# A two-layer graph convolution with a mixture-of-experts block on one core: the pair-table scatters wait for the degree sums, duplicates are summed by trees, and 56 dense units stand in front of the first gather group

## The chip, the cores and the metric

The kernel runs on one core of one Trainium2 chip. The metric is the device time of one execution in microseconds (us). A core has five engines with instruction streams of their own: TensorE (PE), VectorE (DVE), ScalarE (ACT), GpSimd (POOL) and SyncE (SP). They meet through semaphores. SP's direct DMAs go through a hardware queue (q1), POOL's indirect ones, which read a list of row numbers from SBUF, through a software queue (q0).

## What is computed

The input is a graph of N = 6250 nodes with 256 features and 100,000 weighted edges sorted by destination. Cut to what matters:

```
def gcn_conv(x, src, dst, w, W, b, n):
    xw = x @ W
    deg = segment_sum(w, dst, n)
    dinv = where(deg > 0, rsqrt(deg), 0)
    norm = dinv[src] * w * dinv[dst]
    return segment_sum(xw[src] * norm[:, None], dst, n) + b

def gnn(x):                      # self loops of weight 1 are appended to the edges
    out = relu(gcn_conv(x, ..., W1, b1))
    out = gcn_conv(out, ..., W2, b2)
    return relu(batch_norm(out) + x)

x = x + gnn(layernorm(x))
x = x + moe(layernorm(x))        # 8 experts, 256 -> 512 -> 256, the best 2 of each row
```

## The kernel before

Nodes are 49 tiles of 128. Edges are put on the partitions as 784 columns of 128 (`ET`), and 14 columns (`GT`) make a group, so there are 56 groups (`NG`). A group's destinations lie within a window of 128 nodes that starts at `base`. Each layer sums messages in two ways.

- **Dense.** The first 16 groups (`DG`) go through a table in DRAM, `pair_weights`: for each group and each source node a row of 128 destination weights. The table is 51 MB, in 4 blocks (`NB`) of 4 groups. It is filled with zeros by four DMAs of 12,544 KB (L358, on SP), and then 224 indirect DMAs (L479, on POOL; "scatters" below) put one weight per partition, 128 each, into it. PE then multiplies, for each block and each tile of sources, the feature tile with a 128x512 piece of the table: a "dense unit", of which there are 4 x 49 = 196 in a layer (L1272). SP loads the pieces (L374), seven ahead, and for each block in layer 0 it first waits for that block's 56 scatters (`paired`).
- **Gathered.** The other 40 groups (`GG`) take one indirect DMA for each column, 560 in a layer (L492, on POOL; "gathers" below), from `conv_rows`, the feature table in DRAM. DVE builds a 128x128 selection matrix for each (L908) and PE multiplies them (L1287). POOL gathers two groups ahead of PE.

POOL's stream is in the order written: constants, the 224 scatters, a wait for `conv_rows` (L482), the 560 gathers of layer 0, those of layer 1 and then a batch-norm and expert part. PE's stream has `BEFORE[0]` = 74 dense units, then the 40 gather groups with 4 dense units (`PER_GROUP`) within each until 196 are done. Layer 1 has 0 and 5.

Ahead of all this DVE works through one long stream. A scatter overwrites, so two edges with the same source and destination have to be summed first. DVE lays the first 28,672 edges in 112 rows of 256 with a halo, and for distances 1 to 40, eight at a time in five rounds, compares keys (L781), multiplies with the weights (L783), and takes over the eight distances a maximum of the backward equalities (L784, "this edge was already had") and a sum of the weights (L787). Two last reductions join the five rounds (L789, L790). PE turns the result (L1210), DVE makes cell numbers out of it (L796 to L807, the last increments `cells_set`), and the scatters may start. DVE goes on to the degree sums: it prepares (L810 to L833, among these L829 and L832, which write every sixth bf16 element), builds one-hot matrices for 56 groups (L845) that PE multiplies (L1224), and reduces (L853, which increments `deg_summed`). From the degrees come `dinv` and the scale `sc`, then the first feature tiles in `X` and their store in `conv_rows` (L381).

Of the kernel before, what the change touches and what calls it, by code (L numbers as in the profile page):

```python
# [7 lines left out]
BF16 = mybir.dt.bfloat16  # L8
ALU = mybir.AluOpType
ACT = mybir.ActivationFunctionType  # L10
AX_X = mybir.AxisListType.X

P = 128
CH = 7
GT = 14
# [4 lines left out]
RW = 256  # L20
HALO = 48
MAXIN = 40
# [28 lines left out]
def gnn_ffn(nc, x, src, dst, edge_weight, g_W1, g_b1, g_W2, g_b2, g_gamma, g_beta,  # L51
            gate_w, gate_b, e_W1, e_b1, e_W2, e_b2, out):
    N, D = x.shape
    E = src.shape[0]
    NX, _, H = e_W1.shape
    KC = D // P
    HC = H // P
# [17 lines left out]
    DT = DG * GT  # L75
    DR = DT * P // RW
# [4 lines left out]
    RH = HALO + RW + HALO  # L81
# [7 lines left out]
    with ExitStack() as ctx:  # L89
        def sb(name, cols, dt=F32):  # L90
            return ctx.enter_context(nc.sbuf_tensor(name, [P, cols], dt))

        def sem(name):
            return ctx.enter_context(nc.semaphore(name))
# [3 lines left out]
        arena = sb("arena", NX * (KC * H + HC * D))  # L98
# [7 lines left out]
        at = 2 * GT * D  # L106
        G = arena[:, 0:at]
        S = arena[:, at:at + 2 * GT * P]
        eqw = arena[:, at:at + 8 * RW]
        parts = arena[:, at + 8 * RW:at + (8 + MAXIN // 8) * RW]  # L110
        assert (8 + MAXIN // 8) * RW <= 2 * GT * P
        at += 2 * GT * P
        A_in = arena[:, at:at + ASLOTS * BW]
        rows_at = at + ASLOTS * BW
# [11 lines left out]
        at = 0  # L126
        def early(cols, dt=F32):
            nonlocal at
            n = cols if dt == F32 else cols // 2
            at += n  # L130
            return ACC[:, at - n:at].bitcast(dt) if dt != F32 else ACC[:, at - n:at]
# [9 lines left out]
        tile_col = early(2)  # L141
        tile_i = early(NG).bitcast(I32)
        tile_f = early(2 * NG)
        eq8 = early(8 * (HALO + RW))
        had = early(MAXIN // 8 * RW)
        assert at <= KC * NP

        at = 0
# [22 lines left out]
        at = ffn_at  # L171
# [45 lines left out]
        def bank(b, cols, n=1):  # L217
            return psum[:, b:b + n, :].rearrange("p b f -> p (b f)")[:, 0:cols]
# [12 lines left out]
        lob_ready, deg_summed, deg_spread, deg_turned = [sem(n) for n in ("lob_ready", "deg_summed", "deg_spread", "deg_turned")]  # L231
# [3 lines left out]
        pairs_summed, pairs_turned, cells_set = sem("pairs_summed"), sem("pairs_turned"), sem("cells_set")  # L235
# [30 lines left out]
        LOADS = 9  # L266
        ROW_LOADS = 8
        Q = NT
        BEFORE = (74, 0)
        PER_GROUP = (4, 5)  # L270

        def units_of(layer):
            

            n, plan = BEFORE[layer], []
            for g in range(GG):
# [8 lines left out]
        def sliding(row, at, n, step, width):  # L285
            a = row[:, at:at + 1]
            return bass.AP(a.tensor, a.offset, [a.ap[0], [step, n], [1, width]])
# [29 lines left out]
        with nc.Block() as block:  # L317
# [119 lines left out]
            def _(pool):  # L437
                chain = Chain(pool, pool_chain)
# [33 lines left out]
                general = pool.value_load(flag_i[0:1, 0:1], min_val=0, max_val=1)  # L472
                with pool.If(general == 0):
                    pool.wait_ge(cells_set, 1)
                    for t in range(DT):
                        b = t // (BG * GT)
                        if t % (BG * GT) == 0:
                            pool.wait_ge(filled[b], 16)
                        pool.indirect_dma_start(pairs, bass.IndirectOffsetOnAxis(cell_i[:, t:t + 1], 0),  # L479
                                                cell_w[:, t:t + 1], None).then_inc(paired[b], 16)  # L480
                pool.wait_ge(src_ready, 1)
                pool.wait_ge(sc_set, 1)  # L482
                for layer in range(2):
                    for n in range(2):
                        pool.wait_ge(y_stored[n], 16 * SLOT_CH[n] * (layer + 1))
                    with pool.If(general == 0):
                        for k in range(GG):
                            if k >= 2:
                                pool.wait_ge(summed, GG * layer + k - 1)
                            for j in range(GT):  # L490
                                n, t = k % 2 * GT + j, (DG + k) * GT + j
# [219 lines left out]
            def _(dve):  # L711
                chain, gen_chain, chain_fast = [Chain(dve, x) for x in (dve_chain, sem_gen_chain, fast_chain)]
                v = nc.vector
# [34 lines left out]


                dve.wait_ge(ld_rows, 16 * ROW_LOADS)  # L750
                seen, first = eq8[0:DR, 0:RH], eq8[0:DR, RH:2 * RH]
                v.tensor_copy(seen, src_h[0:DR, :])
                chain(v.tensor_copy(first, dst_h[0:DR, :]))
                chain(v.scalar_tensor_tensor(out=key_h[0:DR, :], in0=first, scalar=float(KEY), in1=seen,
# [19 lines left out]
                SPAN = HALO + RW  # L774
                same = eq8[0:DR, :].rearrange("p (d i) -> p d i", d=8)
                wsame = eqw[0:DR, :].rearrange("p (d i) -> p d i", d=8)
                key, wrow = key_h[0:DR, :], w_h[0:DR, :]

                for c in range(MAXIN // 8):
                    d0 = 8 * c + 1  # L780
                    chain(v.tensor_tensor(same, key[:, 0:SPAN].unsqueeze(1).broadcast_to([DR, 8, SPAN]),  # L781
                                          sliding(key, d0, 8, 1, SPAN), ALU.is_equal))
                    v.tensor_tensor(wsame, same[:, :, HALO:SPAN], sliding(wrow, HALO + d0, 8, 1, RW), ALU.mult)  # L783
                    chain(v.tensor_reduce(had[0:DR, c * RW:(c + 1) * RW],  # L784
                                          sliding(eq8[0:DR, :], HALO - d0, 8, SPAN - 1, RW).rearrange("p d i -> p i d"),
                                          AX_X, ALU.max))
                    chain(v.tensor_reduce(parts[0:DR, c * RW:(c + 1) * RW], wsame.rearrange("p d i -> p i d"),  # L787
                                          AX_X, ALU.add))
                v.tensor_reduce(eq8[0:DR, 0:RW], had[0:DR, :].rearrange("p (c i) -> p i c", i=RW), AX_X, ALU.max)  # L789
                chain(v.tensor_reduce(eqw[0:DR, 0:RW], parts[0:DR, :].rearrange("p (c i) -> p i c", i=RW), AX_X, ALU.add))  # L790
                v.tensor_tensor(eqw[0:DR, RW:2 * RW], eqw[0:DR, 0:RW], wrow[:, HALO:SPAN], ALU.add).then_inc(pairs_summed, 1)


                dve.wait_ge(cells_at, 1)
                cell, hop = eqw[:, 2 * RW:2 * RW + DT], eqw[:, 3 * RW:3 * RW + DT]
                chain(v.scalar_tensor_tensor(out=cell, in0=bank(4, EC, 2)[:, 0:DT], scalar=float(BW),  # L796
                                             in1=dst_rel[:, 0:DT], op0=ALU.mult, op1=ALU.add))
                chain(v.scalar_tensor_tensor(out=cell, in0=cell_at, scalar=float(P), in1=cell, op0=ALU.mult, op1=ALU.add))
# [61 lines left out]
                with dve.Else():  # L860
                    gen_chain(v.tensor_copy(dst_lo[:, :], dst_lo[:, :].bitcast(I32)))
                    gen_chain(v.tensor_copy(dst_hi[:, :], dint[:, :].bitcast(F32)))
                    with dve.Fori(0, ET // (2 * OH)) as i:
                        for h in range(2):
                            dve.wait_ge(oh_free, i * 2 + (h + 1))
                            for j in range(OH):
                                n = h * OH + j
# [241 lines left out]
                for c in range(2 * NCH):  # L1109
                    if c >= 2:  # L1110
                        dve.wait_ge(hot_used, c - 1)
                    rows = slice(c * CH, (c + 1) * CH)
# [68 lines left out]
            def _(pe):  # L1181
# [23 lines left out]
                general = pe.value_load(flag_i[0:1, 0:1], min_val=0, max_val=1)  # L1205

                pe.wait_ge(pairs_summed, 1)
                for x, rows in enumerate((eq8[0:DR, 0:RW], eqw[0:DR, RW:2 * RW])):
                    for h in range(2):
                        ins = m.transpose(bank(0, 2 * 2 * DR)[:, (2 * x + h) * DR:(2 * x + h + 1) * DR],  # L1210
                                          rows[:, h * P:(h + 1) * P], ident[0:DR, 0:DR])
# [23 lines left out]
                with pe.Else():  # L1235
                    m.matmul(bank(7, NT), ident[:, :], zeros[:, 0:NT], start=True, stop=False, skip_group_check=True)
                    with pe.Fori(0, ET // (2 * OH)) as i:
                        for h in range(2):
                            for j in range(OH):
                                n = h * OH + j  # L1240
# [7 lines left out]
                def aggregate(layer):  # L1248
# [14 lines left out]
                    with pe.If(general == 0):  # L1263
                        def dense(n):
                            b, t = divmod(n, NT)
                            mm = layer * UNITS + n
                            u = mm % ASLOTS
                            if t == 0 and b + NB * layer:
                                pe.wait_ge(dense_added, BG * (NB * layer + b))
                            pe.wait_ge(a_in[u], mm // ASLOTS * 16 + 16)  # L1270
                            for c in range(KC):
                                ins = m.matmul(bank(6 + c, BW), X[:, t * D + c * P:t * D + (c + 1) * P],  # L1272
                                               A_in[:, u * BW:(u + 1) * BW], start=(t == 0), stop=(t == NT - 1))
                            ins.then_inc(dense_used, 1)

                        for n in range(BEFORE[layer]):
                            dense(n)
# [172 lines left out]
```

## Time and profile before

| | us |
|---|---|
| median of 3 runs | 2612.36 |
| lowest and highest of them | 2606.39, 2615.34 |
| time of the profiled execution | 2614.58 |
| its span, first to last instruction | 2612.8 |

| engine | busy us | share of the span |
|---|---|---|
| PE | 2068.3 | 79% |
| POOL | 1679.4 | 64% |
| DVE | 900.7 | 34% |
| ACT | 377.9 | 14% |

The profile is of one execution. Its views give a start and a duration for each instruction, in us from the span's start, and in square brackets how long the engine had been idle and what ended that. Issue of an indirect DMA on POOL is counted as busy, and between two of them stand about 0.3 us called "issue". Mean granted clock of TensorE is 0.923 of its full 2.4 GHz.

### The profile page before, as it was taken

Reading aid. Unit: us, or ns where it says so; the run is one execution under the profiler, and the core shown is the slowest. Engines: PE = TensorE matmul, PEld = TensorE weight load, DVE = VectorE, ACT = ScalarE, POOL = GpSimd, SP = SyncE. Lnnn points to the kernel's source line nnn. Section 1 sums busy time; section 2 is a strip of 40 time slices with the busy share of each in tenths; the row PEclk is TensorE's granted clock in tenths of the full one; section 3 lists DMA queues with packets and bytes.
Section 4 is the critical chain, followed back from the end, with each engine's and each line's share of the span. In section 5 each row is a group of like instructions: output and inputs, shape, how many; then the busy total and the mean of one; then the engine's idle time right before and its main releaser. Section 6 shows DMA issues by size and latency. Waiting matters only on the chain.

```text
span 2612.8 us, 34624 instructions
## 1 busy us (share of the span) xinstructions
PE 2068.3 (79%) x10692; PEld 1482.7 (57%) x10693; DVE 900.7 (34%) x2587; ACT 377.9 (14%) x1053; POOL 1679.4 (64%) x1782
## 2 busy tenths in 40 slices
PE   0077977888887877789988889898785488998997
PEld 0073435555555556656555555555564437888886
DVE  7995001212222221153222222222249653332332
ACT  6201000000000000030000000000027613443333
POOL 1477777777777777517777777777536105666665
PEclk9999989999999976699999999999895559999999
DMA  9985545555555533246666666666612226776774
GB/s 325 337 284 164 154 109 153 165 163 165 166 165 165 157 105 105 83 150 184 183 178 181 181 177 181 177 182 178 177 51 71 100 83 169 191 193 173 184 181 112
DMA packets 264392, 431.24 MB, mean 165 GB/s; under 512 B 39664, under 2 KB 147887, under 8 KB 264143
## 3 DMA queue, kind: packets, MB, share of 16 engines
q1 hardware_dynamic: 181455, 253.80, 31.5%
q0 software_dynamic: 81088, 173.80, 25.7%
q10 hardware_dynamic: 1728, 2.13, 0.3%
q8 instruction: 64, 1.05, 0.2%
q14 instruction: 57, 0.47, 0.1%
HBM read 339.36 MB, written 91.16 MB: 165 GB/s over the span
## 4 chain that ended last, share of the span: by engine, by line
POOL 52%; issue 18%; PE 14%; DVE 8%; DMA 6%; POOLq 1%; ACT 1%; SPq 0%; DVEq 0%; ACTq 0%
POOL arena L492 41%; POOL pair_weights L479 9%; DMA ACC<-rows_for_experts,ACC 5%; PE psum L1308 4%; PE psum L1394 3%; PE psum L1402 2%; POOL out_dram L558 2%; PE psum L1369 2%; DMA out_dram<-ACC 1%; PE psum L1322 1%; DVE arena L787 1%; PE psum L1385 1%; DVE ACC L784 1%; DVE stats L1017 1%; DVE edge_cols L1011 1%
## 5 line engine op out<-in xcount | busy, mean ns | idle before, releaser
L492 POOL DMA_INDIRECT arena<-conv_rows,edge_cols x1120 | 1064.4, 950 | 406.1 <-issue 341.0
L1287 PEld LDWEIGHTS psum<-arena 128*128 128x128 f32 x4480 | 610.2, 205 | 446.5 <-issue 381.4
L1287 PE MATMUL psum<-arena 128*128 128x128 f32 x4480 | 662.4, 295 | 232.9 <-DMA arena<-conv_rows,edge_cols 204.2
L1272 PE MATMUL psum<-arena,X 128*128 128x512 f32 x1568 | 743.2, 605 | 9.1 <-DVE ACC L923 9.1
L1272 PEld LDWEIGHTS psum<-arena,X 128*128 128x128 f32 x1568 | 279.4, 195 | 240.2 <-issue 229.5
L932 DVE TENSOR_TENSOR ACC<-ACC,psum 128x256 f32 x80 | 33.7, 422 | 1045.2 <-PE psum L1287 1043.5
L479 POOL DMA_INDIRECT pair_weights<-scale_b,mean_b x224 | 227.1, 1014 | 156.1 <-DVE mean_b L807 88.1
L908 DVE TENSOR_SCALAR arena<-iota,edge_cols 128x128 f32<-128x128 f32 x1120 | 295.9, 362 | 0.3
L558 POOL DMA_INDIRECT out_dram<-ACC x105 | 167.8, 1598 | 73.1 <-issue 47.7
L1394 PE MATMUL psum<-ACC,arena 128*128 128x128 f32 x1680 | 211.4, 280 | 0.2 <-DVE ACC L1154 0.2
L1394 PEld LDWEIGHTS psum<-ACC,arena 128*128 128x128 f32 x1680 | 202.3, 197 | 0.6 <-issue 0.6
L1402 PE MATMUL psum<-arena,ACC 128*128 x840 | 199.5, 381 | 0.7 <-ACT ACC L689 0.7
L1402 PEld LDWEIGHTS psum<-arena,ACC 128*128 128x128 f32 x840 | 152.3, 191 | 17.5 <-issue 1.1
L546 POOL DMA_INDIRECT ACC<-rows_for_experts,ACC x105 | 105.0, 1000 | 84.8 <-DVE ACC L1141 51.0
L623 ACT ACTIVATE X<-tmp,dinv 128x256 f32<-128x256 f32 x49 | 24.9, 508 | 916.6 <-DVE tmp L971 916.6
L689 ACT ACTIVATE ACC<-psum,b1e 128x128 f32<-128x128 f32 x420 | 120.1, 370 | 160.8 <-PE psum L1394 160.8
L1172 DVE TENSOR_TENSOR ACC<-psum,b2e 128x256 f32<-128x256 f32 x105 | 44.7, 426 | 264.6 <-PE psum L1402 264.6
L632 ACT ACTIVATE edge_cols<-ACC 128x256 f32 x49 | 19.5, 415 | 783.6 <-DVE ACC L992 780.7
L1224 PE MATMUL psum<-ACC 128*128 128x6 bf16 x784 | 56.1, 202 | 44.7 <-DVE ACC L845 44.5
L1385 PE MATMUL psum<-ident,ACC 128*128 128x128 f32 x210 | 43.7, 291 | 50.6 <-DMA ACC<-rows_for_experts,ACC 50.1
L519 POOL TENSOR_TENSOR edge_cols<-edge_cols,bet 128x256 f32<-128x256 f32 x49 | 46.1, 976 | 56.3 <-ACT edge_cols L644 56.3
L1224 PEld LDWEIGHTS psum<-ACC 128*128 128x128 bf16 x784 | 51.5, 158 | 49.4 <-DVE ACC L845 49.4
(259 smaller groups left out, 1379.4 us busy)
## 6 DMA issues: line engine op xcount, KB each, us to landing
arena<-pair_weights SPq DMA_DIRECT2D x392, 256.0 KB, 2.8
arena<-in_L_ffn_W_dram SPq DMA_DIRECT2D x113, 512.0 KB, 3.9
pair_weights<-zeros SPq DMA_DIRECT2D x4, 12544.0 KB, 81.3
arena<-conv_rows,edge_cols POOLq DMA_INDIRECT x1120, 2.9
conv_rows<-X SPq DMA_DIRECT2D x14, 896.0 KB, 4.8
X<-in_x_dram SPq DMA_DIRECT2D x12, 896.0 KB, 10.4
rows_for_experts<-ACC SPq DMA_DIRECT2D x7, 910.0 KB, 4.3
out_dram<-X SPq DMA_DIRECT2D x6, 896.0 KB
```

The source lines that it names most:

```text
L479: pool.indirect_dma_start(pairs, bass.IndirectOffsetOnAxis(cell_i[:, t:t + 1], 0), cell_w[:, t:t + 1], None).then_inc(paired[b], 16)
L492: pool.indirect_dma_start(G[:, n * D:(n + 1) * D], None, y_tab[layer], bass.IndirectOffsetOnAxis(srcT[:, t:t + 1], 0)).then_inc(gathered[n ...
L546: pool.indirect_dma_start(xs[:, u * DX:(u + 1) * DX], None, rows_x, bass.IndirectOffsetOnAxis(slot_i[:, n:n + 1], 0)).then_inc(xs_in[u], 16)
L558: pool.indirect_dma_start(out, bass.IndirectOffsetOnAxis(slot_i[:, n:n + 1], 0), ys[:, u * D:(u + 1) * D], None, bounds_check=N - 1, oob_i ...
L689: ins = a.activation(hT[:, slot * H + c * P:slot * H + (c + 1) * P], psum[:, 2 + slot, c * P:(c + 1) * P], ACT.Gelu, bias=b1e[:, bass.ds(e ...
L908: v.tensor_scalar(S[:, n * P:(n + 1) * P], iota[:, 0:P], dst_rel[:, t:t + 1], wT[:, t:t + 1], ALU.is_equal, ALU.mult).then_inc(s_ready, 1)
L1224: ins = m.matmul(bank(2 + h, 6), hot[:, :, j], w_group[:, (h * GT + j) * 6:(h * GT + j + 1) * 6], start=(j == 0), stop=(j == GT - 1))
L1272: ins = m.matmul(bank(6 + c, BW), X[:, t * D + c * P:t * D + (c + 1) * P], A_in[:, u * BW:(u + 1) * BW], start=(t == 0), stop=(t == NT - 1))
L1287: ins = m.matmul(bank(2 * (k % 2) + c, P), G[:, n * D + c * P:n * D + (c + 1) * P], S[:, n * P:(n + 1) * P], start=(j == 0), stop=(j == GT ...
L1308: ins = m.matmul(bank(6 + j % 2, D), acc[:, k, bass.ds(q * P, P)], W[:, k * D:(k + 1) * D], start=(k == 0), stop=(k == KC - 1))
L1394: ins = m.matmul(psum[:, 2 + s, c * P:(c + 1) * P], w1s[:, s4 * KC * H + k * H + c * P:s4 * KC * H + k * H + (c + 1) * P], xsT[:, s * D + ...
L1402: ins = m.matmul(bank(4 + s, D), hT[:, s * H + c * P:s * H + (c + 1) * P], w2e[:, bass.ds(e * (HC * D) + c * D, D)], start=(c == 0), stop= ...
```

## The change

Three things change.

1. POOL waits for `deg_summed` as well, ahead of the first scatter.
2. The two eight-way reductions of each round become trees of element-wise operations (8 to 4 to 2 to 1) and a running maximum and sum, so that the two last reductions go. The equality flags and their maxima are bf16 and no longer f32. A cast makes the maxima f32 again for PE.
3. `BEFORE` is (56, 0) and not (74, 0).

```diff
@@
-        BEFORE = (74, 0)
+        BEFORE = (56, 0)
@@
                     pool.wait_ge(cells_set, 1)
+                    pool.wait_ge(deg_summed, 1)
                     for t in range(DT):
@@
-        eq8 = early(8 * (HALO + RW))
-        had = early(MAXIN // 8 * RW)
+        eq8 = early(8 * (HALO + RW), BF16)
+        had8 = early(8 * RW, BF16)
+        had, had_f = early(RW, BF16), early(RW)
@@
+                had3 = had8[0:DR, :].rearrange("p (d i) -> p d i", d=8)
                 for c in range(MAXIN // 8):
                     ...
-                    chain(v.tensor_reduce(had[0:DR, c * RW:(c + 1) * RW],
-                                          sliding(eq8[0:DR, :], HALO - d0, 8, SPAN - 1, RW).rearrange("p d i -> p i d"),
-                                          AX_X, ALU.max))
-                    chain(v.tensor_reduce(parts[0:DR, c * RW:(c + 1) * RW], wsame.rearrange("p d i -> p i d"),
-                                          AX_X, ALU.add))
-                v.tensor_reduce(eq8[0:DR, 0:RW], had[0:DR, :].rearrange("p (c i) -> p i c", i=RW), AX_X, ALU.max)
-                chain(v.tensor_reduce(eqw[0:DR, 0:RW], parts[0:DR, :].rearrange("p (c i) -> p i c", i=RW), AX_X, ALU.add))
-                v.tensor_tensor(eqw[0:DR, RW:2 * RW], eqw[0:DR, 0:RW], wrow[:, HALO:SPAN], ALU.add).then_inc(pairs_summed, 1)
+                    chain(v.tensor_tensor(had3[:, 0:4], sliding(eq8[0:DR, :], HALO - d0, 4, SPAN - 1, RW),
+                                          sliding(eq8[0:DR, :], HALO - d0 + 4 * (SPAN - 1), 4, SPAN - 1, RW), ALU.max))
+                    v.tensor_tensor(had3[:, 4:6], had3[:, 0:2], had3[:, 2:4], ALU.max)
+                    chain(v.tensor_tensor(wsame[:, 0:4], wsame[:, 0:4], wsame[:, 4:8], ALU.add))
+                    v.tensor_tensor(had3[:, 6], had3[:, 4], had3[:, 5], ALU.max)
+                    chain(v.tensor_tensor(wsame[:, 0:2], wsame[:, 0:2], wsame[:, 2:4], ALU.add))
+                    v.tensor_tensor(had[0:DR, :], had3[:, 6], had3[:, 6] if c == 0 else had[0:DR, :], ALU.max)
+                    chain(v.tensor_tensor(wsame[:, 0], wsame[:, 0], wsame[:, 1], ALU.add))
+                    chain(v.tensor_tensor(wsum[0:DR, :], wsame[:, 0], wrow[:, HALO:SPAN] if c == 0 else wsum[0:DR, :],
+                                          ALU.add))
+                v.tensor_copy(had_f[0:DR, :], had[0:DR, :]).then_inc(pairs_summed, 1)
```

On POOL, at the start of the scatters, the kernel before has these rows; what stands in brackets is the semaphores that an instruction waits for, and a count is that of equal instructions in a row.

```order
L473 COMPARE_AND_BRANCH
L479 DMA pair_weights<-scale_b,mean_b 12873728x1 [waits filled0,cells_set]
L479 DMA pair_weights<-scale_b,mean_b 12873728x1 x55
L479 DMA pair_weights<-scale_b,mean_b 12873728x1 [waits filled1]
L479 DMA pair_weights<-scale_b,mean_b 12873728x1 x55
```

The changed kernel has these at the same place.

```order
L476 COMPARE_AND_BRANCH
L483 DMA pair_weights<-scale_b,mean_b 12873728x1 [waits filled0,deg_summed,cells_set]
L483 DMA pair_weights<-scale_b,mean_b 12873728x1 x55
L483 DMA pair_weights<-scale_b,mean_b 12873728x1 [waits filled1]
L483 DMA pair_weights<-scale_b,mean_b 12873728x1 x55
```

Only the first scatter waits for one thing more; the 223 others and all gathers stand behind it in the same stream.

On DVE, one round of the duplicate sums was this (`ACC` holds the equalities, `arena` keys and weights).

```order
L781 TENSOR_TENSOR ACC<-arena 112x2432
L783 TENSOR_TENSOR arena<-ACC,arena 112x2048 [waits dve_chain]
L784 TENSOR_REDUCE ACC<-ACC 112x256
L787 TENSOR_REDUCE arena<-arena 112x256 [waits dve_chain]
L781 TENSOR_TENSOR ACC<-arena 112x2432 [waits dve_chain]
```

It is now this.

```order
L786 TENSOR_TENSOR ACC<-arena 112x2432
L788 TENSOR_TENSOR arena<-ACC,arena 112x2048 [waits dve_chain]
L789 TENSOR_TENSOR ACC<-ACC 112x1024
L791 TENSOR_TENSOR ACC<-ACC 112x512 [waits dve_chain]
L792 TENSOR_TENSOR arena<-arena 112x1024
L793 TENSOR_TENSOR ACC<-ACC 112x256 [waits dve_chain]
L794 TENSOR_TENSOR arena<-arena 112x512
L795 TENSOR_TENSOR ACC<-ACC 112x256 [waits dve_chain]
L796 TENSOR_TENSOR arena<-arena 112x256
L797 TENSOR_TENSOR arena<-arena 112x256 [waits dve_chain]
L786 TENSOR_TENSOR ACC<-arena 112x2432 [waits dve_chain]
```

Two reductions of 2048 elements have become eight operations of 1024 elements or fewer; those that write `ACC` are bf16, those that write `arena` f32.

On PE, the start of layer 0's sums was this (L1260 turns feature tiles, L1272 is a dense unit's multiplication, of which a unit has two, L1287 a gathered column's).

```order
L1260 MATMUL psum<-ident,X 128x128 x98
L1263 COMPARE_AND_BRANCH
L1272 MATMUL psum<-arena,X 128x512 x148
L1287 MATMUL psum<-arena 128x128 x8
L1272 MATMUL psum<-arena,X 128x512 x2
```

It is now this.

```order
L1267 MATMUL psum<-ident,X 128x128 x98
L1270 COMPARE_AND_BRANCH
L1279 MATMUL psum<-arena,X 128x512 x112
L1294 MATMUL psum<-arena 128x128 x8
L1279 MATMUL psum<-arena,X 128x512 x2
```

Eighteen units (36 multiplications) have moved from in front of the first gather group into later groups, so that units are in the first 35 groups and no longer in the first 31.

## Rows read from the trace of the kernel before

**Rows 1.** The page's fourth part: the chain that ended last, by engine and line.
```profile
POOL 52%; issue 18%; PE 14%; DVE 8%; DMA 6%; POOLq 1%; ACT 1%; SPq 0%; DVEq 0%; ACTq 0%
POOL arena L492 41%; POOL pair_weights L479 9%; DMA ACC<-rows_for_experts,ACC 5%; PE psum L1308 4%; PE psum L1394 3%; PE psum L1402 2%; POOL out_dram L558 2%; PE psum L1369 2%; DMA out_dram<-ACC 1%; PE psum L1322 1%; DVE arena L787 1%; PE psum L1385 1%; DVE ACC L784 1%; DVE stats L1017 1%; DVE edge_cols L1011 1%
```

**Rows 2.** Timeline of POOL (start us, us, instruction): first and last scatter, layer 0's gathers.
```profile
97.15 1.28 POOL L479 DMA_INDIRECT pair_weights<-scale_b,mean_b  x1 [88.15 <-DVE mean_b L807]
...
391.31 0.96 POOL L479 DMA_INDIRECT pair_weights<-scale_b,mean_b  x1 [0.31 <-issue]
392.57 0.99 POOL L492 DMA_INDIRECT arena<-conv_rows,edge_cols  x1 [0.30 <-issue]
...
1093.95 0.95 POOL L492 DMA_INDIRECT arena<-conv_rows,edge_cols  x1 [0.30 <-issue]
```

**Rows 3.** Timeline of PE: dense units before the first group, and that group.
```profile
241.53 86.05 PE L1272 MATMUL psum<-arena,X 128*128 128x512 f32 x196
331.08 46.23 PE L1272 MATMUL psum<-arena,X 128*128 128x512 f32 x100 [3.50 <-DVE ACC L923]
396.70 2.05 PE L1287 MATMUL psum<-arena 128*128 128x128 f32 x8 [19.39 <-DMA arena<-conv_rows,edge_cols]
...
407.38 1.13 PE L1287 MATMUL psum<-arena 128*128 128x128 f32 x8 [0.15 <-DMA arena<-conv_rows,edge_cols]
```

**Rows 4.** Timeline of DVE: the first round of duplicate sums, and their end.
```profile
28.06 2.68 DVE L781 TENSOR_TENSOR ACC<-arena 112x2432 f32<-112x2432 f32 x1
...
32.99 3.61 DVE L784 TENSOR_REDUCE ACC<-ACC 112x256 f32<-112x2048 f32 x1
...
40.32 2.69 DVE L781 TENSOR_TENSOR ACC<-arena 112x2432 f32<-112x2432 f32 x1
...
93.82 0.42 DVE L791 TENSOR_TENSOR arena<-arena 112x256 f32<-112x256 f32 x1
94.16 0.38 DVE L796 SCALAR_TENSOR_TENSOR arena<-psum,edge_cols 128x224 f32<-128x224 f32 x1
...
96.57 0.28 DVE L807 CAST mean_b<-arena 128x224 int32<-128x224 f32 x1
```

**Rows 5.** Timeline of DVE: two-input operations of other sizes and types.
```profile
18.73 0.97 DVE L740 TENSOR_TENSOR edge_cols<-edge_cols,base_f 128x784 f32<-128x784 f32 x1
...
101.09 1.09 DVE L823 TENSOR_TENSOR ACC<-edge_cols,ACC 128x896 f32<-128x896 f32 x1
...
104.66 7.97 DVE L829 TENSOR_TENSOR ACC<-ACC 128x784 bf16<-128x784 bf16 x3
...
122.92 1.09 DVE L845 TENSOR_TENSOR ACC<-ACC 128x1792 bf16<-128x1792 bf16 x1
```

**Rows 6.** Timeline of POOL: scatters beside DVE's L829, and beside little work.
```profile
108.22 2.30 POOL L479 DMA_INDIRECT pair_weights<-scale_b,mean_b  x1 [0.30 <-issue]
110.82 2.29 POOL L479 DMA_INDIRECT pair_weights<-scale_b,mean_b  x1 [0.30 <-issue]
...
213.21 0.96 POOL L479 DMA_INDIRECT pair_weights<-scale_b,mean_b  x1 [0.30 <-issue]
...
230.88 0.95 POOL L479 DMA_INDIRECT pair_weights<-scale_b,mean_b  x1 [0.30 <-issue]
```

**Rows 7.** Timeline of DVE: the reduction that ends the degree sums.
```profile
196.66 0.50 DVE L853 TENSOR_REDUCE ACC<-ACC 128x112 f32<-128x336 f32 x1
```

**Rows 8.** Windows: busy us (and count) of each engine, granted clock, DMA.
```profile
core 0: us, PE busy (x) PEld busy (x) DVE busy (x) ACT busy (x) POOL busy (x), PEclk, DMA share, GB/s
523.00:653.00 130.00, 107.30 (x524) 71.39 (x523) 28.45 (x105) 0.00 (x0) 98.58 (x104) 0.95 0.56 164
930.00:1095.00 165.00, 117.75 (x533) 101.53 (x533) 34.23 (x125) 0.00 (x0) 124.98 (x132) 0.66 0.37 105
```

**Rows 9.** Timeline of ACT (end of the moments) and SP (stores of the feature table).
```profile
78.70 0.20 ACT L598 ACTIVATE tmp<-tmp 128x1 f32<-128x1 f32 x1
...
203.99 13.58 SPq L381 DMA_DIRECT2D conv_rows<-X  x7
```

More of the change, by code:

```diff
@@ L109, in gnn_ffn @@
         eqw = arena[:, at:at + 8 * RW]
-        parts = arena[:, at + 8 * RW:at + (8 + MAXIN // 8) * RW]
-        assert (8 + MAXIN // 8) * RW <= 2 * GT * P
+        wsum = arena[:, at + 8 * RW:at + 9 * RW]
+        cell, hop = [arena[:, at + (9 + n) * RW:at + (9 + n) * RW + DT] for n in range(2)]
+        assert 11 * RW <= 2 * GT * P
         at += 2 * GT * P
@@ L143, in gnn_ffn @@
         tile_f = early(2 * NG)
-        eq8 = early(8 * (HALO + RW))
-        had = early(MAXIN // 8 * RW)
+        eq8 = early(8 * (HALO + RW), BF16)
+        had8 = early(8 * RW, BF16)
+        had, had_f = early(RW, BF16), early(RW)
+        int_f = early(2 * RH)
         assert at <= KC * NP
@@ L750, in _ @@
                 dve.wait_ge(ld_rows, 16 * ROW_LOADS)
-                seen, first = eq8[0:DR, 0:RH], eq8[0:DR, RH:2 * RH]
+                seen, first = int_f[0:DR, 0:RH], int_f[0:DR, RH:2 * RH]
                 v.tensor_copy(seen, src_h[0:DR, :])
@@ L783, in _ @@
                     v.tensor_tensor(wsame, same[:, :, HALO:SPAN], sliding(wrow, HALO + d0, 8, 1, RW), ALU.mult)
-                    chain(v.tensor_reduce(had[0:DR, c * RW:(c + 1) * RW],
-                                          sliding(eq8[0:DR, :], HALO - d0, 8, SPAN - 1, RW).rearrange("p d i -> p i d"),
-                                          AX_X, ALU.max))
-                    chain(v.tensor_reduce(parts[0:DR, c * RW:(c + 1) * RW], wsame.rearrange("p d i -> p i d"),
-                                          AX_X, ALU.add))
-                v.tensor_reduce(eq8[0:DR, 0:RW], had[0:DR, :].rearrange("p (c i) -> p i c", i=RW), AX_X, ALU.max)
-                chain(v.tensor_reduce(eqw[0:DR, 0:RW], parts[0:DR, :].rearrange("p (c i) -> p i c", i=RW), AX_X, ALU.add))
-                v.tensor_tensor(eqw[0:DR, RW:2 * RW], eqw[0:DR, 0:RW], wrow[:, HALO:SPAN], ALU.add).then_inc(pairs_summed, 1)
+                    chain(v.tensor_tensor(had3[:, 0:4], sliding(eq8[0:DR, :], HALO - d0, 4, SPAN - 1, RW),
[9 more added lines that the diff above has]
+                v.tensor_copy(had_f[0:DR, :], had[0:DR, :]).then_inc(pairs_summed, 1)
                 dve.wait_ge(cells_at, 1)
-                cell, hop = eqw[:, 2 * RW:2 * RW + DT], eqw[:, 3 * RW:3 * RW + DT]
                 chain(v.scalar_tensor_tensor(out=cell, in0=bank(4, EC, 2)[:, 0:DT], scalar=float(BW),
@@ L1207, in _ @@
                 pe.wait_ge(pairs_summed, 1)
-                for x, rows in enumerate((eq8[0:DR, 0:RW], eqw[0:DR, RW:2 * RW])):
+                for x, rows in enumerate((had_f[0:DR, :], wsum[0:DR, :])):
                     for h in range(2):
```

## The prediction

> **What bounds the kernel now.** I read the page's chain of waits first, because the change puts a wait into POOL's stream. The chain names POOL for 52% of the span, and most of the 18% called "issue" is the gap between POOL's instructions; the gathers (L492) alone hold 41% and the scatters (L479) 9% [rows 1]. So I went to POOL's timeline. The first scatter starts at 97.15, and what ended POOL's idle time is DVE's last step of the duplicate sums (L807). The last scatter starts at 391.31, and 1.26 us later, with nothing between but the usual 0.30 us of issue, the first gather. From there the 560 gathers of layer 0 run to 1093.95 [rows 2], 701.4 us for 559 steps, 1.255 us each. From 97 us on POOL never waits for anybody until layer 0's sums are complete.
>
> Is anybody else near that bound? PE's timeline says no. PE has done its 74 dense units at 377.3 and then sits 19.39 us until the first gathered rows land [rows 3]. In the groups it is busy 107.3 of 130 us while it still has dense units, and 117.75 of 165 us, at a granted clock of 0.66, when they are used up [rows 8]. POOL sets the pace in both stretches. What follows the gathers (linear layer, layer 1, norm, experts) starts from their end and does not depend on when in absolute time that is. **A microsecond by which the first gather moves is a microsecond of the whole.** All terms below are therefore terms of one time, the start of the first gather, now 392.57.
>
> **The tree.** A round of duplicate sums takes 40.32 - 28.06 = 12.26 us. Comparison and multiplication take 32.99 - 28.06 = 4.93 of it, the two reductions 7.33 [rows 4]. Five rounds from 28.06 end at 89.4, and from there to L796 at 94.16 lie the two last reductions and an addition, 4.8 us [rows 4]. The comparison still reads f32 and I keep the 4.93 us.
>
> The eight tree operations I cost from DVE's other two-input operations. 256 f32 elements take 0.42 us [rows 4] and 896 take 1.09 [rows 5], so an element costs 0.00105 us and an instruction 0.15. That gives 1.22 us for 1024 and 0.69 for 512. An instruction that the next one needn't wait for is overlapped by 0.08 (0.42 us long, next start after 0.34 [rows 4]); for one that is waited for I add 0.03. The f32 half (1024, 512, 256, 256, all waited for) is 1.25 + 0.72 + 0.45 + 0.45 = 2.87 us. The bf16 half has the same sizes, one waited for and three not: at the f32 price 1.25 + 0.61 + 0.34 + 0.34 = 2.54 us. L845 does 1792 bf16 elements in 1.09 us [rows 5], half the price of an element; at that price it is 0.72 + 0.34 + 0.20 + 0.20 = 1.46 us. A round becomes 4.93 + 2.87 + (1.46 to 2.54) = 9.26 to 10.34 us, so 1.9 to 3.0 us are saved five times, 9.6 to 15.0. Of the 4.8 us at the end one cast of 256 elements stays, 0.3, which saves 4.5. Together 14.1 to 19.5 us. No row has bf16 with shifted rows as the first maximum reads them, so I take the middle, **17 us**.
>
> The Trainium skill ("VectorE: DVE Perf Modes", Mode 2×_1P) wants 4-byte alignment for two 16-bit elements per cycle, and the first maximum of each round starts at an odd element. By that it alone would stay at the f32 price, 0.53 us more in each round, and the saving would be 16.9 us. The same skill's "Vector Engine (DVE) Microarchitecture Reference" says that alignment makes no difference, which gives 19.5. No row here decides between them.
>
> **The wait.** `deg_summed` comes with the end of L853, now at 196.66 + 0.50 = 197.16 [rows 7]. All of DVE's way there (preparation, 56 one-hot groups) is one stream behind the duplicate sums, so it comes 17 us earlier, at 180.2. From L807's end, 96.85, to the first scatter is 0.3 us [rows 2, 4]; I take the same here. First scatter: **180.5** and not 97.15, 83.3 us later. What ACT has to deliver for DVE's stream (the moments) is complete at 78.9 [rows 9], so it does not hold the degree stage back.
>
> Behind the waiting scatter stand 223 scatters and every gather, and behind the gathers PE, DVE and all that follows. There is no second thing for POOL to do meanwhile.
>
> **What the wait gives back on POOL.** The scatter stage lasts 392.57 - 97.15 = 295.4 us now, 224 scatters at 1.319 [rows 2]. Beside little work it goes at (230.88 - 213.21) / 14 = 1.262 us. Beside L829, it was 2.60 us (110.82 - 108.22) [rows 6]. Moved behind the degree sums, the scatters have almost none of DVE's work beside them except the first feature tiles: 224 x 1.262 = 282.7 us, 12.7 less. First gather: 180.5 + 282.7 = **463.2**, 70.6 us later than 392.57.
>
> **What it gives back on DVE.** L829 takes 7.97 us for three operations of 784 elements, 2.65 each, where 0.97 would be the f32 price [rows 5]. Do the scatters hold it up? An f32 operation of 784 elements with POOL idle takes 0.97 us, and the line above (0.15 + 784 x 0.00105) fitted to one beside scatters (L823) gives 0.97 too [rows 5]. So scatters do not slow a neighbouring two-input operation. L829 and L832 differ in writing every sixth bf16 element, which the change keeps. An upper bound: in a cycle of 2.60 us POOL works undisturbed for at most the 0.96 us that a free scatter needs [rows 6], so the six operations can have waited at most 6 x 0.96 = 5.8 us. I take 0. The degree loop gains nothing either: its 1792 elements in 1.09 us [rows 5] are what the line gives at half price per element.
>
> The Trainium skill ("SBUF — State Buffer", Who interferes with whom) says that a DVE operation with two SBUF inputs and a GpSimd one that reads SBUF exclude each other, and whoever started first makes the other wait. The trace agrees for one direction, scatters of 2.30 us against 0.96 [rows 6]. If it held in the other direction as well it would hand back up to the 5.8 us and no more.
>
> **The 18 moved units cost nothing.** PE gets its first piece of the table after 56 scatters, 180.5 + 70.7 = 251.2, and some 4 us of landing and load: about 255 instead of 241.5. At 86.05 / 49 = 1.76 us a unit [rows 3], 56 units and the 3.5 us wait after the first block end near 357, 110 us before the first gathered rows at 463 + 4. (74 would end near 389, just as early.) In the groups, 14 gathers take 17.6 us, and PE with four units needs 107.3 / 130 x 17.6 = 14.5 us [rows 8]. So four more groups with units cost nothing, as long as PE has its clock. The feature table's stores end now at 217.6 [rows 9], before any of the times above; a little more or less there is hidden by 240 us of scatters.
>
> **The sum.** -17 (tree) + 100.3 (first scatter waits for `deg_summed` as it is timed now, 197.46 - 97.15) - 12.7 (free scatters) = +70.6 us. The profiled execution took 2614.58, so 2685.2. It lies 2.2 us above the median of 2612.36, against which it is 2683. I say **2684**.
>
> **Rivals.**
> - *The degree stage gets faster without the scatters*: the six strided operations held up by POOL, as bounded above, +64.8 us, 2678. For it: DVE and POOL run in step there. Against: L823 beside scatters is not slowed. 10%.
> - *The tree gives nothing*, because shifted bf16 rows cost as the strided writes of L829 do (3.4 ns an element). The 2048 bf16 elements of a round would cost 7 us and the round 14.8, 2.5 more than now: five times that, less 4.5, is 8 us lost and +95.6, 2709; with a tree merely as slow as the reductions +83, 2696. Against: reads and writes of the tree are contiguous within a row of 256. 5%.
> - *PE becomes the bound in the first groups.* After 110 idle us its clock is low. After 19.39 idle us eight multiplications took 2.05 us, and 11 us later 1.13 [rows 3]. If the low clock stayed, a group would need up to 14.5 x 2.05 / 1.13 = 26 us against 17.6, 8.7 us lost in each group. Two groups of lead cover the first two or so. One to three groups beyond that are +9 to +26: 2693 to 2710. Against: the clock was back within 11 us. 5%.
> - *Not slower*: the scatters' pace is not POOL's own but comes from sharing the DMA engines with the zero fill and the loads. To break even 224 scatters must go in 392.57 - 180.5 = 212.1 us, 0.947 each, that is without the 0.30 us between them. Then the time is 2614 or less. Against: 1.262 is the pace at 213 us and also at 391 [rows 2, 6], with and without dense loads beside it, and the gathers' pace too. 2%.
> - That the wait costs nothing because POOL isn't needed before: excluded, since PE already waits for the first gather.
>
> **How the numbers follow.** The forecast (+62 to +80 us with the tree's bounds and the measured spread of 2606 to 2615) has 78%. The range is 2672 to 2698: it takes in the first rival wholly and the near parts of the second and third. Within 0.3% (8 us, about what a measurement of this kernel can tell from no change) nobody but the last rival can land: faster 1%, same 1%, slower 98%.
>
> **What the changed profile would show.** POOL idle until about 180 us with L860 (the reduction of the degree sums) as its releaser; scatters of 0.96 us from the first on; first gather near 463; a round of duplicate sums of 9.3 to 10.4 us; PE idle for about 110 us ahead of the first group; then the distance from first gather to the end unchanged at 2220 us. The prediction is wrong if scatters run at another pace than 1.262, if L836 and L839 drop from 2.65 us to under 1.7, or if POOL has waits between gathers.

## The result and the profile after

The changed kernel takes 2680.49 us (median of 8 runs, 2673.72 to 2688.57) against 2611.18 (8 runs, 2606.39 to 2617.82). The ratio is **1.0265**, with a 95% interval of 1.0246 to 1.0285. That is 69.3 us more. The forecast was 2684, in a range of 2672 to 2698.

The page of the changed kernel has every engine busy for a little less time than before (ACT by only 0.4 us) in a longer span. Its line on the span and the first part (busy us, share, instructions):

```profile
span 2679.6 us, 34652 instructions
PE 2039.7 (76%) x10692; PEld 1459.3 (54%) x10693; DVE 881.9 (33%) x2615; ACT 377.5 (14%) x1053; POOL 1666.5 (62%) x1782
```

POOL's timeline answers to [rows 2]: first and last scatter, first and last gather of layer 0.

```profile
178.92 1.17 POOL L483 DMA_INDIRECT pair_weights<-scale_b,mean_b  x1 [169.93 <-DVE ACC L860]
...
460.91 0.96 POOL L483 DMA_INDIRECT pair_weights<-scale_b,mean_b  x1 [0.31 <-issue]
462.17 0.99 POOL L496 DMA_INDIRECT arena<-conv_rows,edge_cols  x1 [0.30 <-issue]
...
1163.67 0.95 POOL L496 DMA_INDIRECT arena<-conv_rows,edge_cols  x1 [0.30 <-issue]
```

POOL now sits idle for 169.93 us, and L860, the reduction that ends the degree sums, ends it. The first gather is at 462.17, where it was at 392.57 [rows 2]: 69.6 us later. In the whole, the span grew by 66.8 us and the median by 69.3.

DVE's timeline answers to [rows 4] and [rows 5]: one round of duplicate sums, the end of the sums, and the strided writes, which now have an idle POOL beside them.

```profile
28.48 2.68 DVE L786 TENSOR_TENSOR ACC<-arena 112x2432 bf16<-112x2432 f32 x1
31.19 2.29 DVE L788 TENSOR_TENSOR arena<-ACC,arena 112x2048 f32<-112x2048 bf16 x1
33.40 0.68 DVE L789 TENSOR_TENSOR ACC<-ACC 112x1024 bf16<-112x1024 bf16 x1
34.12 0.43 DVE L791 TENSOR_TENSOR ACC<-ACC 112x512 bf16<-112x512 bf16 x1
34.46 1.22 DVE L792 TENSOR_TENSOR arena<-arena 112x1024 f32<-112x1024 f32 x1
...
37.77 2.69 DVE L786 TENSOR_TENSOR ACC<-arena 112x2432 bf16<-112x2432 f32 x1
...
75.18 0.38 DVE L803 SCALAR_TENSOR_TENSOR arena<-psum,edge_cols 128x224 f32<-128x224 f32 x1
...
85.59 7.97 DVE L836 TENSOR_TENSOR ACC<-ACC 128x784 bf16<-128x784 bf16 x3
...
177.54 0.50 DVE L860 TENSOR_REDUCE ACC<-ACC 128x112 f32<-128x336 f32 x1
```

A round takes 37.77 - 28.48 = 9.29 us, where it took 12.26. From the first comparison to the first operation on the cell numbers it is 46.7 us instead of 66.1, 19.4 less. And L836 takes 7.97 us with POOL idle, to the last digit what L829 took beside the scatters [rows 5].

PE's timeline answers to [rows 3].

```profile
253.74 86.24 PE L1279 MATMUL psum<-arena,X 128*128 128x512 f32 x196 [36.61 <-DMA arena<-pair_weights]
343.07 13.85 PE L1279 MATMUL psum<-arena,X 128*128 128x512 f32 x28 [3.09 <-DVE ACC L930]
466.36 2.05 PE L1294 MATMUL psum<-arena 128*128 128x128 f32 x8 [109.44 <-DMA arena<-conv_rows,edge_cols]
...
473.33 1.50 PE L1294 MATMUL psum<-arena 128*128 128x128 f32 x12
```

PE waits 36.61 us for the first piece of the table and 109.44 us for the first gathered rows. Eight multiplications take 2.05 us right after that, and 7 us later twelve take 1.50. The granted clock is 0.50 of 2.4 GHz from 462 to 472, 0.91 from 472 to 475 and 1.00 from 475 on, so TensorE ran at its lower level (1.2 GHz) for about the first 6 us of the gather groups.

### The profile page after: what moved, and what is told of

The parts are those of the page before. It is cut to its first block, busy times and chain, and to the rows that moved or that the text cites. A ratio compares the mean times of both kernels' runs of the same rounds, so it can differ in the third digit from the quotient of the medians.

```text
span 2679.6 us, 34652 instructions
## 1 busy us (share of the span) xinstructions
PE 2039.7 (76%) x10692; PEld 1459.3 (54%) x10693; DVE 881.9 (33%) x2615; ACT 377.5 (14%) x1053; POOL 1666.5 (62%) x1782
## 4 chain that ended last, share of the span: by engine, by line
POOL 50%; issue 18%; PE 14%; DVE 9%; DMA 6%; POOLq 1%; ACT 1%; DVEq 0%; SPq 0%; ACTq 0%
POOL arena L496 39%; POOL pair_weights L483 8%; DMA ACC<-rows_for_experts,ACC 4%; PE psum L1315 4%; PE psum L1401 2%; PE psum L1409 2%; POOL out_dram L562 2%; PE psum L1376 2%; DMA out_dram<-ACC 1%; DVE ACC L852 1%; PE psum L1231 1%; PE psum L1329 1%; DVE stats L1024 1%; PE psum L1392 1%; DVE edge_cols L1018 1%
## 5 line engine op out<-in xcount | busy, mean ns | idle before, releaser
L496 POOL DMA_INDIRECT arena<-conv_rows,edge_cols x1120 | 1063.9, 950 | 407.8 <-issue 340.6
L1294 PEld LDWEIGHTS psum<-arena 128*128 128x128 f32 x4480 | 592.0, 199 | 528.5 <-issue 467.8
L1294 PE MATMUL psum<-arena 128*128 128x128 f32 x4480 | 635.8, 288 | 313.2 <-DMA arena<-conv_rows,edge_cols 287.1
L1279 PE MATMUL psum<-arena,X 128*128 128x512 f32 x1568 | 751.2, 608 | 44.7 <-DMA arena<-pair_weights 36.6
L939 DVE TENSOR_TENSOR ACC<-ACC,psum 128x256 f32 x80 | 33.7, 422 | 1095.2 <-PE psum L1294 1093.5
L483 POOL DMA_INDIRECT pair_weights<-scale_b,mean_b x224 | 214.9, 960 | 237.9 <-DVE ACC L860 169.9
L1409 PEld LDWEIGHTS psum<-arena,ACC 128*128 128x128 f32 x840 | 152.3, 191 | 17.6 <-issue 1.1
L636 ACT ACTIVATE edge_cols<-ACC 128x256 f32 x49 | 19.5, 415 | 784.1 <-DVE ACC L999 781.2
L930 DVE TENSOR_TENSOR ACC<-ACC,psum 128x256 f32 x32 | 13.5, 421 | 214.4 <-PE psum L1279 204.0
```

Source lines behind the costliest of these rows:

```text
L496: pool.indirect_dma_start(G[:, n * D:(n + 1) * D], None, y_tab[layer], bass.IndirectOffsetOnAxis(srcT[:, t:t + 1], 0)).then_inc(gathered[n ...
L1294: ins = m.matmul(bank(2 * (k % 2) + c, P), G[:, n * D + c * P:n * D + (c + 1) * P], S[:, n * P:(n + 1) * P], start=(j == 0), stop=(j == GT ...
L1409: ins = m.matmul(bank(4 + s, D), hT[:, s * H + c * P:s * H + (c + 1) * P], w2e[:, bass.ds(e * (HC * D) + c * D, D)], start=(c == 0), stop= ...
```

## Experiments

The theory under test is that POOL's stream sets the time, and each microsecond by which the first gather moves is one of the whole. The rivals are that the scatters cost DVE time, that PE has become the bound, that the place of the dense units matters, and that the slow scatters are worth avoiding by a wait. The comparisons are with the kernel before on the same chip.

### The wait taken out

```diff
-                    pool.wait_ge(deg_summed, 1)
```

> The changed kernel without the wait for the degree sums (trees and 56 units stay). Theory (time is the start of the first gather, POOL's stream sets it): the duplicate sums end as in the changed kernel, so the first scatter starts near 78.2 and not 97.15; scatters beside the strided writes are slow again and the stage lasts about 295.4 us as before; first gather near 373.6, 88.6 us ahead of the changed kernel and 19 ahead of the kernel before: about 2592 us. Rival (the scatters cost DVE time, so that the wait bought part of the earlier degree sums): the end of the degree sums moves from 178.0 to 182 or later. Rival (PE has become the bound with 56 units): first gather early, but the time stays above 2600.

Measured: 2588.51 us, ratio to before 0.9923 (0.9895 to 0.9951). POOL and DVE at the place in question:

```profile
76.69 1.28 POOL L482 DMA_INDIRECT pair_weights<-scale_b,mean_b  x1 [67.69 <-DVE mean_b L813]
...
87.77 2.30 POOL L482 DMA_INDIRECT pair_weights<-scale_b,mean_b  x1 [0.31 <-issue]
90.37 2.29 POOL L482 DMA_INDIRECT pair_weights<-scale_b,mean_b  x1 [0.30 <-issue]
```
```profile
84.21 7.97 DVE L835 TENSOR_TENSOR ACC<-ACC 128x784 bf16<-128x784 bf16 x3
91.88 0.30 DVE L836 COPY dscr<-zeros 128x1 f32<-128x1 f32 x1
```

The first fence is POOL's timeline and the second DVE's. Scatters beside the strided writes are slow again (2.30 us), but the strided writes are not: 7.97 us with the scatters, 7.97 us without. The degree sums' reduction starts at 176.2, so the rival that the wait bought earlier degree sums falls. (This profiled execution began the duplicate sums at 26.99 us and that of the changed kernel at 28.48, so some 1.4 us of the difference are none of the wait's.) The rival that PE has become the bound wanted more than 2600 us and falls too. The first gather is at 372.4 and the scatter stage lasts 295.7 us. Without the wait the two other parts make the kernel 19 us faster; the wait turns that into a loss. Its price is 2680.5 - 2588.5 = 92 us by the medians and 462.2 - 372.4 = 89.8 by the first gather.

### The wait alone

```diff
                     pool.wait_ge(cells_set, 1)
+                    pool.wait_ge(deg_summed, 1)
```

This is the kernel before with that line, with its reductions and its 74 units.

> The kernel before with the wait alone (reductions and 74 units stay). Theory: degree sums end at 197.2 as before, first scatter near 198.0, 283.3 us of undisturbed scatters, first gather near 481.3, 88.7 us late: about 2700 us. Rival (the scatters slow DVE's strided writes by up to 5.8 us): degree sums end near 191.4 and the time is about 2694.

Measured: 2693.27 us, ratio 1.0328 (1.0299 to 1.0357). The degree sums' reduction starts at 196.8, as before (196.66 [rows 7]), so nothing was given back on DVE. First scatter 198.2, first gather 481.4, as expected (481.3). The time came out 7 us under the expected 2700. Some 4 us of that is that the kernel before had a median of 2607.6 on this chip and not 2611.2; the rest lies behind the gathers (see the last section).

### The trees alone

```diff
-        BEFORE = (56, 0)
+        BEFORE = (74, 0)
```

This is on top of the kernel without the wait.

> The changed kernel without the wait and with 74 dense units in front again, that is, the kernel before with the trees alone. Theory (where the units stand costs nothing while POOL sets the pace): the same as without the wait at 56 units, about 2592 us, within 3 us. Rival (units in front of the groups relieve PE, or units within the groups keep its clock up): a difference of over 5 us either way.

Measured: 2589.49 us, ratio 0.9926 (0.9900 to 0.9951). With 56 units it was 0.9923 in the same series of runs, first gather at 372.4 there and 372.7 here. Where the 18 units stand costs or gains nothing that can be measured here. With the wait in place they were not moved by themselves, but from layer 0's first gather to layer 1's last it is 1469.8 us with the wait alone (74 units) and 1470.5 in the changed kernel (56).

### A quarter of the scatters ahead of the wait

```diff
                             pool.wait_ge(filled[b], 16)
+                        if t == BG * GT:
+                            pool.wait_ge(deg_summed, 1)
```

Block 0's 56 scatters of the 224 now go ahead of the wait.

> The changed kernel with the wait for the degree sums moved behind the first 56 scatters. Theory (the wait costs exactly POOL's idle time, less what undisturbed scatters give back): 56 scatters from 78.2 to about 160, idle to 178.9, 168 scatters of 1.264 us, first gather near 391.3, 17.7 us later than without the wait: about 2610 us. Rival (the wait costs by being there, through later blocks and PE's units): clearly above, 2630 or more.

Measured: 2605.15 us, ratio 0.9982 (0.9965 to 1.0000), first gather at 390.1. Compared with the kernel without a wait it is 17.6 us later by the first gather (expected 17.7) and 16.6 by the medians. POOL's timeline shows the whole of it, one gap of 18.54 us; the first 56 scatters have run meanwhile.

```profile
158.04 1.03 POOL L484 DMA_INDIRECT pair_weights<-scale_b,mean_b  x1 [0.30 <-issue]
177.61 0.96 POOL L484 DMA_INDIRECT pair_weights<-scale_b,mean_b  x1 [18.54 <-DVE ACC L861]
178.87 0.96 POOL L484 DMA_INDIRECT pair_weights<-scale_b,mean_b  x1 [0.31 <-issue]
```

The same wait on the same event costs 18 us or 90, by how much of POOL's work may go ahead of it.

### A wait that only avoids the slow scatters

```diff
-                    pool.wait_ge(deg_summed, 1)
+                    pool.wait_ge(lob_ready, 1)
```

`lob_ready` is first incremented by the first one-hot matrix, right behind the strided writes.

> The changed kernel whose scatters wait for the first one-hot matrix of the degree sums (so only for DVE's preparation, the strided writes included) and no longer for the sums. Theory: first scatter near 105.8, then 224 scatters at 1.27 us, first gather near 390.5, 72 us ahead of the changed kernel: about 2609 us, so the 27.6 us of waiting past 78.2 give back about 11. Rival (nothing is given back): 27.6 us above the version without a wait, about 2620. Rival (the waiting pays off once the slow scatters are avoided): 2592 or less.

Measured: 2604.14 us, ratio 0.9986 (0.9970 to 1.0002). First scatter 103.5, first gather 389.1, a stage of 285.6 us. Against the kernel without a wait, POOL idles 26.8 us longer and gets 10.2 back, so that the first gather is 16.6 us later. Avoiding the contention by waiting costs more than the contention.

### The strided writes made contiguous, with the wait

```diff
-                split = w_split.rearrange("p (t s k) -> p t s k", s=2, k=3)
+                split = w_split.rearrange("p (s k t) -> p s k t", s=2, k=3)
 ...
-                            v.tensor_copy(w_group[:, h * 6 * GT:(h + 1) * 6 * GT],
-                                          w_split[:, bass.ds(i * (12 * GT) + h * 6 * GT, 6 * GT)])
+                            v.tensor_copy(w_group[:, h * 6 * GT:(h + 1) * 6 * GT].rearrange("p (x t) -> p x t", x=6),
+                                          w_split.rearrange("p (x t) -> p x t", x=6)[:, :, bass.ds(i * (2 * GT) + h * GT, GT)])
```

PE then reads a column's six weights with a stride of 14.

> The changed kernel with the split weights of the degree sums laid out in six planes, so that the six operations that wrote every sixth bf16 element write contiguously. Theory (the stride makes them slow, not the scatters): 2.65 us each fall to 0.6 to 1.0, the degree sums end 10 to 12.5 us earlier, and with the wait in place so does everything: about 2669 us. Rival (something else makes them slow, such as the DMA traffic of the fill): still 2.65 us each and 2680. The copy of 84 elements for each group now reads six runs and may take a little longer; 0.05 us would cost 2.8 us.

Measured: 2665.17 us, ratio 1.0216 (1.0190 to 1.0241). DVE's timeline:

```profile
85.44 1.52 DVE L836 TENSOR_TENSOR ACC<-ACC 128x784 bf16<-128x784 bf16 x3
86.88 0.15 DVE L837 COPY dscr<-zeros 128x1 f32<-128x1 f32 x1
...
90.83 0.19 DVE L850 COPY ACC<-ACC 128x84 bf16 x1
```

Three operations take 1.52 us where they took 7.97. The layout was the cause and not the scatters. The copy of 84 elements costs 0.19 us as before. The first scatter moves to 166.5 and the first gather to 450.0, 12.2 us ahead of the changed kernel; the medians differ by 15.3, but come from different series of runs.

### Contiguous writes without the wait: the best version

This is the same layout with the line of the wait taken out.

> The same layout in planes without the wait: the two things that helped together. Theory: the scatters beside those six operations took 2.3 to 2.8 us against 0.96 because those operations held POOL up; with operations of 0.6 to 1.0 us, that ends after some 5 us and not 16, and 6 to 10 us of the 12.7 us come back: first gather near 366, about 2584 us. Rival (any two-input operation of DVE holds a scatter up, short or long, and POOL loses its share in each): 2590 to 2592, no gain.

Measured: 2576.46 us, ratio **0.9886** (0.9863 to 0.9909). First scatter 76.0, first gather 363.8, a stage of 287.8 us where the kernel without a wait needed 295.7. DVE's timeline of the six operations, and POOL's from just before them to just after:

```profile
83.52 1.52 DVE L835 TENSOR_TENSOR ACC<-ACC 128x784 bf16<-128x784 bf16 x3
...
85.13 1.52 DVE L838 TENSOR_TENSOR ACC<-ACC 128x784 bf16<-128x784 bf16 x3
```
```profile
82.17 1.48 POOL L482 DMA_INDIRECT pair_weights<-scale_b,mean_b  x1 [0.30 <-issue]
83.96 0.96 POOL L482 DMA_INDIRECT pair_weights<-scale_b,mean_b  x1 [0.31 <-issue]
85.22 1.31 POOL L482 DMA_INDIRECT pair_weights<-scale_b,mean_b  x1 [0.30 <-issue]
86.84 0.96 POOL L482 DMA_INDIRECT pair_weights<-scale_b,mean_b  x1 [0.30 <-issue]
```

The six operations last 3.1 us instead of 16, and the scatters beside them take 0.96 and 1.31 us instead of 2.3 to 2.8. So 7.9 us of the 12.2 that the wait gave back are to be had without waiting. By the first gather this is 8.6 us better than the kernel without a wait (12 us by the medians, taken on different chips). This kernel beats both the kernel before and the changed one.

### All of them together

| kernel | first scatter | degree sums end | first gather | median us |
|---|---|---|---|---|
| contiguous, no wait | 76.0 | 163.5 | 363.8 | 2576.5 |
| no wait | 76.7 | 176.7 | 372.4 | 2588.5 |
| no wait, 74 units | 77.1 | 177.1 | 372.7 | 2589.5 |
| wait for the first one-hot | 103.5 | 175.7 | 389.1 | 2604.1 |
| wait behind 56 scatters | 76.8 | 176.8 | 390.1 | 2605.2 |
| before | 97.2 | 197.2 | 392.6 | 2606.5 to 2611.2, three series of runs |
| contiguous, with the wait | 166.5 | 165.6 | 450.0 | 2665.2 |
| changed | 178.9 | 178.0 | 462.2 | 2680.5 |
| wait alone | 198.2 | 197.3 | 481.4 | 2693.3 |

The order by first gather is the order by time. Between the first row and the last, the first gather moves by 117.6 us and the time by 116.8, 0.99 us for each. Median less first gather lies between 2211.8 and 2218.6 us in all of them, while the runs of one kernel before alone spread over 11 to 18 us.

## Why the prediction was right

**What bounds it.** "A microsecond by which the first gather moves is a microsecond of the whole" held in all nine kernels, within the few us that the table leaves. From layer 0's first gather to layer 1's last it is 1469.3 us in the kernel before, 1470.5 in the changed one, and 1469.1 to 1470.6 in all seven experiments.

**The tree.** Estimated 14.1 to 19.5 us, taken 17. The degree sums end at 178.04 instead of 197.16, 19.1 us earlier, and the tree's own stretch is 19.4 us shorter: the upper bound. The whole bf16 half runs at half the f32 price of an element. That holds for the first maximum too, whose input rows start at an odd element and at an even one by turns: 0.68 us for 1024 elements, where f32 takes 1.22. Of the two pages of the Trainium skill that I weighed, the one by which alignment makes no difference ("Vector Engine (DVE) Microarchitecture Reference", Performance modes) agrees with the trace, and the 4-byte rule of "VectorE: DVE Perf Modes" (Mode 2×_1P) doesn't. Taking the middle cost 2 us of accuracy; the comparison and multiplication kept their 4.92 us.

Why a tree wins at all the prediction took from prices and not from a reason. In a round, reductions and tree go through about as many elements (2048), but the f32 reduction takes 3.65 us and the four f32 operations of the tree 2.74 (the bf16 half 1.69 for 3.61). Two rows of the kernel before suggest why: a reduction over contiguous elements cost no more per element than a two-input operation (0.97 us for 784, as L740 in [rows 5]), while L787 reads its eight distances with a stride. No run separates the stride from the shape of the output, so this stays an inference.

```profile
19.74 0.97 DVE L744 TENSOR_REDUCE bad<-edge_cols 128x1 f32<-128x784 f32 x1
...
36.63 3.65 DVE L787 TENSOR_REDUCE arena<-arena 112x256 f32<-112x2048 f32 x1
```

**The wait.** First scatter forecast at 180.5, seen at 178.92: 2.1 us less from the tree, and 0.9 us instead of 0.3 from the reduction's end to the scatter. With the kernel that has the wait alone the term stands by itself: 198.2 - 97.15 = 101.1 us against 100.3 in the sum.

**What the wait gives back.** Forecast 12.7 us from undisturbed scatters, with 282.7 us for 224. The stage lasted 462.17 - 178.92 = 283.3 us, 12.2 us less than before (295.4). In the kernel before six scatters of 2.29 to 2.81 us, all beside L829 and L832, make up 8.7 us of this, and 31 of 1.0 to 1.5 us most of the rest. On DVE I took 0 and kept an upper bound of 5.8 us as a rival. It is 0 within 0.2 us: L836 is unchanged with POOL idle, and the wait alone left the end of the degree sums where it was. The exclusion in the Trainium skill ("SBUF — State Buffer", Who interferes with whom) shows for these operations in one direction only: POOL was held up (2.30 us against 0.96), DVE was not (7.97 us either way). The timelines do show DVE a little slower beside scatters in small operations with one input. A cast of 56 elements takes 0.37 us in the kernel before and 0.20 in the changed one; the five kernels with scatters there have 0.36 or 0.37, the four without 0.20.

```profile
98.05 0.37 DVE L814 CAST ACC<-ACC 128x56 f32<-128x56 int32 x1
```
```profile
79.08 0.20 DVE L821 CAST ACC<-ACC 128x56 f32<-128x56 int32 x1
```

**The 18 units.** Forecast nothing, with PE at 255, done near 357 and idle for 110 us; seen 253.74, 356.9 and 109.44. The rival in which PE becomes the bound after so long a pause falls with what ended POOL's idle time ahead of the 1120 gathers of both layers (L496; us in total, times).

```profile
  issue: 340.6, 1118
  DMA conv_rows<-X: 66.0, 1
  PE psum L1294: 1.2, 1
```

One single gather waited for PE, for 1.2 us, at 1266.8 in layer 1. None waited in layer 0, so the two groups of lead covered the 6 us or so at the lower clock.

**Not slower.** It needed 0.947 us a scatter. The pace was 1.264 us, 283.3 / 224. It does not depend on what the DMA engines do: windows show POOL as busy while they are 99% busy with the fill (kernel before) as from 230 to 240 in the changed kernel, at a DMA share of 0.02 and with PE, DVE and ACT at rest (7.61 us of 10). So the pace is not the DMA engines' or a neighbour's.

```profile
core 0: us, PE busy (x) PEld busy (x) DVE busy (x) ACT busy (x) POOL busy (x), PEclk, DMA share, GB/s
170.00:180.00 10.00, 7.63 (x109) 6.96 (x108) 9.75 (x24) 0.00 (x0) 7.56 (x9) 1.00 0.99 316
```

**The sum.** +70.6 forecast; +69.6 by the first gather, +69.3 by the medians (2680.5 against 2684, a difference of 0.1%). The mechanism was right term by term, but part of this closeness is luck: the tree gave 2.1 us more than forecast, and the late first scatter (0.6) and the smaller give-back (0.5) took half of that back. Nor can the medians tell 69.3 from 64 or 74, by the interval of the ratio.

## What to carry to other kernels

An engine that is never idle from its first instruction of a stage on is the clock of that stage: price a new wait by how long that engine will sit still, less what its work gains by running undisturbed, and then ask what stands behind the wait in the same stream. The contention, most of it in six scatters, is worth 12 us here and no more, and two thirds of it are cured at the instruction that causes it (a layout, 0.51 us for 2.65) and not by a pause of the one that suffers. A change of several parts should be timed part by part: a gain of 19 us lay under a loss of 90.

## What was unexpected of the hardware

- A DVE operation that writes 784 bf16 elements at every sixth place took 2.65 us (7.97 for three), the same into six contiguous planes 0.51 (1.52 for three). The prediction gave 10% to POOL as a cause, as the two engines ran in step, but POOL only follows.
- The same operation holds POOL's scatters up (2.30 us against 0.96) in its strided form, and hardly in its contiguous one (0.96 and 1.31).
- What differs between the profiled executions behind the first gather lies nearly all in the last stage. From the last gather of layer 1 to the end it is 750.9 us in the profile of the kernel before, 747.0 in the changed one, 738.0 in the best version and 741.4 with the wait alone, while the 1470 us before that agree within 1.5 us. So the distance from first gather to the end, forecast as 2220 us, was 2217.4 in the changed kernel. What makes the last stage vary is not known.
